# Context loaded a second time in 32-wide pieces and turned by VectorE, the bias added by GpSimd, u spread by transposes

## The edit

The context is loaded twice: as rows, with another order of tokens over the partitions, and in pieces of 32 floats laid out so that VectorE's 32x32 block transposes give the features-by-tokens form straight into the banks T0 and T1. The eight TensorE transposes of the context are gone. The bias matmul that opened each of h0 and h1 is gone; GpSimd adds b to x1b, the copy of x1 that is later added to h. u is spread by transposes instead of plain matmuls. Some orders change: scores of the next batch go ahead of the eT transposes, the low halves of the merged weight's first parts go behind the normalising of e, the low half of cT's second part goes behind the moments of y, and the similarity product waits for the halves of its inputs one by one.

```diff
+        ctx_blocks = sb("ctx_blocks", [P, NB, C, BLK])          # NB = 8, C = 4, BLK = 32
...
-            cv = ctx_in.rearrange("b (t p) d -> b p t d", p=P)
+            cv = ctx_in.rearrange("b (t j q) d -> b q t j d", j=TT, q=R)
+            cb = ctx_in.rearrange("b (t n) d -> b t (n d)", n=NB).rearrange("b t (m q k) -> b q t m k", q=R, k=BLK)
...
+            def load_blocks(b):
+                for q in range(R):
+                    sp.dma_start(ctx_blocks[q * BLK:(q + 1) * BLK].rearrange("t n c k -> t (n c) k"), cb[b, q])\
+                        .then_inc(blocks_loaded, 16)
+
+            def load_ctx(b):
+                for q in range(R):
+                    sp.dma_start(ctx_sb[q * BLK:(q + 1) * BLK], cv[b, q]).then_inc(ctx_loaded, 16)
...
                 if "att" in on and "xa" in on:
+                    wait_filled(sp, "cT1", i - 1)
+                    load_blocks(n)
                     sp.wait_ge(ctx_split, m + 1)
-                    sp.dma_start(ctx_sb[:], cv[n]).then_inc(ctx_loaded, 16)
+                    load_ctx(n)
...
                 if "pre" in on:
                     root("x", p)                                  # GpSimd
+                if "xa" in on:
+                    pool.wait_ge(x1b_copied, 16 * (m + 1))
+                    for t in range(TT):
+                        last = pool.tensor_tensor(x1b[:, t, :], x1b[:, t, :], b_rows[:], ALU.add)
+                    last.then_inc(x1b_ready, 1)
...
+                def turn_blocks(h):                               # VectorE
+                    bank = BANK[f"cT{h}"]
+                    dve.wait_ge(drained[bank], fill_number(f"cT{h}", i) - 1)
+                    for c in range(2 * h, 2 * h + 2):
+                        at = (c % 2) * S
+                        last = dve.transpose(ps[bank][:, at:at + S].rearrange("p (n t) -> p n t", t=BLK),
+                                             ctx_blocks[:, :, c, :])
+                    last.then_inc(filled[bank], 1)
...
                     last.then_inc(ew_rest_f, 1)
+                    dve.wait_ge(blocks_loaded, 16 * R * (n + 1))
+                    turn_blocks(0)
+                    turn_blocks(1)
                 if "xa" in on:
-                    dve.wait_ge(x1b_copied, 16 * (m + 1))
+                    dve.wait_ge(x1b_ready, m + 1)
                     add_features(0)
                     stats_y(0)
                 if "att" in on:
-                    psum_lo("cT", cT, cT_hi, 2, n, i)
+                    psum_lo("cT", cT, cT_hi, 2, n, i, (0,))
                 if "xa" in on:
                     add_features(1)
                     stats_y(1)
                     layernorm_moments("y", m)
+                if "att" in on:
+                    psum_lo("cT", cT, cT_hi, 2, n, i, (1,))
...
-                        last = pe.matmul(dst[:, t * P:(t + 1) * P], u[:, t:t + 1].to_broadcast([P, P]), ident[:],
-                                         start=True, stop=True)
+                        last = transpose(dst[:, t * P:(t + 1) * P], u[:, t:t + 1].to_broadcast([P, P]))
...
                     for t in range(TT):
-                        pe.matmul(claim(f"h{t}", i)[:], per_row[:].to_broadcast([P, P]), b_pair[:], start=True, stop=False)
-                        features(t, hqT, lambda c: parts(wqv2, ALL, c, ALL), False)
+                        claim(f"h{t}", i)
+                        features(t, hqT, lambda c: parts(wqv2, ALL, c, ALL), False, True)
...
-                if "att" in on:
-                    pe.wait_ge(ctx_loaded, 16 * (n + 1))
-                    turn("cT", lambda t, c: ctx_sb[:, t, c * P:(c + 1) * P], i)
```

More of the change, by code:

```diff
@@ L38 @@
 R = H // G
+BLK = 32
+NB = S // BLK
 EPS = 1e-5
@@ L96, in build @@
         b_sim_col = sb("b_sim_col", [P, 1])
-        b_pair = sb("b_pair", [P, D], F32R)
-        per_row = sb("per_row", [P, 1], F32R)
+        b_rows = sb("b_rows", [P, D])
         w2_col = sb("w2_col", [P, C])
@@ L189, in build @@
         prev_ready = {n: sem(f"prev_{n}") for n in ("xk", "xr")}
-        b_hi, b_ready, rest_ready = sem("b_hi"), sem("b_ready"), sem("rest_ready")
+        rest_ready, x1b_ready, blocks_loaded = sem("rest_ready"), sem("x1b_ready"), sem("blocks_loaded")
         split["hc"] = hc_ready
@@ L296, in step @@
                 if "att" in on:
[L297 to L300, removed]
+                    wait(sp, x1_done, n)
                     sp.dma_start(x_res[:], xv[n]).then_inc(x_res_loaded, 16)
                 if "att" in on and "xa" in on:
+                    wait_filled(sp, "cT1", i - 1)
+                    load_blocks(n)
                     sp.wait_ge(ctx_split, m + 1)
-                    sp.dma_start(ctx_sb[:], cv[n]).then_inc(ctx_loaded, 16)
+                    load_ctx(n)
                 if "ffn" in on:
@@ L312, in step @@
                         load_staged(k)
-                    sp.dma_start(ctx_sb[:], cv[0]).then_inc(ctx_loaded, 16)
+                    load_blocks(0)
+                    load_ctx(0)
                 if isinstance(i, int) and i == 0:
@@ L331, in _ @@
             pool.memset(prev[:, :, 0:1], 0.0).then_inc(consts_ready, 1)
-            pool.memset(x_res[:, 0, 0:1], 2.0 / P).then_inc(consts_ready, 1)
             pool.wait_ge(ident_zero, 1)
@@ L344, in _ @@
             pool.dma_start(w1_row[:], w_sim[0:D].partition_broadcast(P)).then_inc(small_loaded, 16)
-            pool.dma_start(x1[:, 0, :], b_qv.partition_broadcast(P)).then_inc(small_loaded, 16)
+            pool.dma_start(b_rows[:], b_qv.partition_broadcast(P)).then_inc(small_loaded, 16)
             pool.dma_start(b_sim_col[:], b_sim.partition_broadcast(P)).then_inc(small_loaded, 16)
-            pool.wait_ge(consts_ready, 6)
+            pool.wait_ge(consts_ready, 5)
             def root(n, b):
@@ L384, in step @@
                 if "xa" in on:
-                    pool.wait_ge(ctx_loaded, 16 * (m + 1))
+                    pool.wait_ge(ctx_loaded, 16 * R * (m + 1))
                     wait_filled(pool, "k1" if "ffn" in on else "sim", i)
@@ L400, in step @@
                     root("x", p)
+                if "xa" in on:
+                    if isinstance(m, int) and m == 0:
+                        pool.wait_ge(small_loaded, 7 * 16)
+                    pool.wait_ge(x1b_copied, 16 * (m + 1))
+                    for t in range(TT):
+                        last = pool.tensor_tensor(x1b[:, t, :], x1b[:, t, :], b_rows[:], ALU.add)
+                    last.then_inc(x1b_ready, 1)
                 if "att" in on:
@@ L436, in staged_hi @@
                     copy(dst[:, 2 * h:2 * h + 2, :], stage[n % len(stage)]).then_inc(w_hi, 1)
-            act.wait_ge(consts_ready, 6)
+            act.wait_ge(consts_ready, 5)
             copy(ub_sum[:], neg_shift[:])
@@ L512, in step @@
                     act.wait_ge(small_loaded, 7 * 16)
-                    copy(b_pair[:], x1[:, 0, :]).then_inc(b_hi, 1)
-                    copy(per_row[:], x_res[:, 0, 0:1]).then_inc(b_hi, 1)
                 if "ffn" in on:
@@ L568, in step @@
                     merged_hi(1)
[L569 to L572, removed]
                 if "pre" in on:
@@ L577, in step @@
                             .then_inc(drained[BANK[f"xT{h}"]], 1)
+                if "xa" in on:
+                    if "ffn" in on:
+                        wait_filled(act, "v1", i)
+                    merged_hi(2)
+                    merged_hi(3)
                 if isinstance(i, int) and i == -1:
@@ L741, in step @@
                             .then_inc(rest_ready, 1)
-                    dve.wait_ge(b_hi, 2)
-                    dve.tensor_tensor(b_pair[P // 2:, :], x1[P // 2:, 0, :], b_pair[P // 2:, :].bitcast(F32),
-                                      ALU.subtract).then_inc(b_ready, 1)
                 if "ffn" in on:
@@ L844, in step @@
                     merge(1)
-                    merged_lo(0)
-                    merged_lo(1)
                 if "att" in on:
@@ L851, in step @@
                     normalise("e", lambda t: e[:, t, :], lambda t: x1[:, t, :], n)
+                if "xa" in on:
+                    merged_lo(0)
+                    merged_lo(1)
                 if "xa" in on:
@@ L905, in _ @@
             ALL = slice(None)
-            pe.wait_ge(consts_ready, 6)
+            pe.wait_ge(consts_ready, 5)
             def turn_weights(n):
@@ L998, in weighted, with features @@
                     tokens_by(name, claim(name, i), source, lambda c: parts(wT[weights], ALL, c, ALL), t)
-                def features(t, lhs, rhs, stop):
+                def features(t, lhs, rhs, stop, start=False):
                     name = f"h{t}"
-                    tokens_by(name, ps[BANK[name]], lhs, rhs, t, False, stop)
+                    tokens_by(name, ps[BANK[name]], lhs, rhs, t, start, stop)
                 def feature_half(t):
@@ L1014, in similarity @@
                     for c in range(C):
+                        if t == 0 and c % 2 == 0:
```

(20 more changed lines are left out.)

## The program it belongs to

```python
x = x + attn(layernorm(x))              # 16 heads of 32, causal, q = k = v = layernorm(x)
x = x + xattn(layernorm(x), ctx)        # below
x = x + ffn(layernorm(x))               # token mix, sigmoid gate, squared relu

# xattn(e, c):  w1, w2, w3 = w_sim in three parts
Sim = (e @ w1)[:, :, None] + (c @ w2)[:, None, :] + einsum('bid,bjd->bij', e * w3, c) + b_sim
A = softmax(Sim, axis=2);  hq = einsum('bij,bjd->bid', A, c)
Batt = softmax(max(Sim, axis=2), axis=1)
hc = einsum('bi,bid->bd', Batt, e)[:, None, :]
return concatenate([e, hq, e * hq, e * hc], -1) @ W_qv + b_qv
```

## Where the time went without the edit

| what | value |
|---|---|
| time, median of 3 runs | 1887.97 us (1886.8 to 1888.04) |
| the profiled execution's own time | 1887.11 us |
| its span in the profile | 1885.4 us |
| TensorE busy | 1817.3 us (96%) |
| VectorE busy | 1381.7 us (73%) |
| ScalarE busy | 984.4 us (52%) |
| GpSimd busy | 631.2 us (33%) |
| TensorE busy in the 1600 us from 100 to 1700 | 1585.89 us, granted clock 1.00 |
| VectorE tensor_scalar, 128x256, mean | 411 ns |
| VectorE subtract 128x512 from SBUF (line 712), mean, area_m / area_k | 1713 / 693 ns |
| GpSimd add 128x512 (line 367), mean | 1506 ns |
| context load, 512 KB, issue to landing, median | 3.4 us |
| VectorE's wait for rstd before it normalises y | 0.82 us |

### One profiled run, no edit

The page is one execution under the profiler, slowest core; times in us unless marked ns, Lnnn a source line. Parts: engine busy times, 40 slices in busy tenths (PEclk is TensorE's granted clock), DMA queues, the critical chain, the costliest instruction groups (busy, mean ns, idle before and its releaser), DMA issues. The chain is left out here.

```text
span 1885.4 us, 40953 instructions
## 1 busy us (share of the span) xinstructions
PE 1817.3 (96%) x14960; PEld 1518.6 (81%) x14960; DVE 1381.7 (73%) x2867; ACT 984.4 (52%) x1716; POOL 631.2 (33%) x690
## 2 busy tenths in 40 slices
PE   5799999999999999999999999999999999999987
PEld 3588888888888888888888888888888888888876
DVE  3677777777777777777777777777777777777763
ACT  4465545565545565545565545465545465545442
POOL 2334333334333334233334233334233334233320
PEclk8899999999999999999999999999999999999998
DMA  6111110111110111110111110111110111110100
GB/s 210 48 46 56 44 43 35 47 54 56 44 47 30 50 50 56 44 49 29 50 50 56 44 54 24 50 50 56 44 56 22 53 47 56 44 56 22 46 18 17
DMA packets 44086, 92.08 MB, mean 49 GB/s; under 512 B 3488, under 2 KB 3488, under 8 KB 44064
## 3 DMA queue, kind: packets, MB, share of 16 engines
q1 hardware_dynamic: 43744, 91.24, 13.7%
q0 software_dynamic: 320, 0.53, 0.1%
HBM read 58.20 MB, written 16.78 MB: 40 GB/s over the span
## 5 line engine op out<-in xcount | busy, mean ns | idle before, releaser
L352 POOL TENSOR_TENSOR rstd<-var,neg_half 128x2 f32<-128x2 f32 x96 | 81.8, 852 | 612.2 <-DVE var L659 612.1
L360 POOL TENSOR_SCALAR_AFFINE_SELECT probs<-probs 128x512 f32<-128x512 f32 x256 | 156.6, 635 | 225.7 <-ACT probs L455 225.7
L420 ACT ACTIVATE area_m<-tmp 128x512 fp32r<-128x512 f32 x128 | 80.9, 632 | 282.9 <-DVE tmp L707 253.0
L455 ACT ACTIVATE probs<-ps_scores,neg_shift 128x1536 f32<-128x1536 f32 x128 | 196.8, 1538 | 0.6 <-PE ps_scores L945 0.6
L409 POOL TENSOR_TENSOR area_e<-tmp,area_e 128x512 fp32r<-128x512 f32 x64 | 81.3, 1290 | 269.8 <-ACT area_e L420 269.8
L895 PE MATMUL D<-wqv_hi,area_x 128*128 128x512 f32 x512 | 169.4, 392 | 0.0
L895 PE MATMUL D<-wqv_hi,area_e 128*128 128x512 f32 x512 | 166.1, 395 | 0.0
L420 ACT ACTIVATE area_k<-tmp 128x512 fp32r<-128x512 f32 x128 | 80.6, 630 | 142.5 <-DVE tmp L707 134.0
L726 DVE TENSOR_TENSOR x<-D,x1b 128x512 f32<-128x512 f32 x64 | 44.3, 692 | 109.7 <-PE D L895 109.7
L895 PE MATMUL T<-area_m,wkT_hi 128*128 128x256 f32 x512 | 98.6, 293 | 16.3 <-DVE area_m L644 14.1
L895 PEld LDWEIGHTS D<-wqv_hi,area_x 128*128 128x128 f32 x512 | 96.1, 188 | 21.1
(11 more groups left out here) (192 smaller groups left out, 4974.7 us busy)
## 6 DMA issues: line engine op xcount, KB each, us to landing
e<-in_x SPq DMA_DIRECT2D x32, 512.0 KB, 3.9
ctx_sb<-in_ctx SPq DMA_DIRECT2D x32, 512.0 KB, 3.4
x_res<-in_x SPq DMA_DIRECT2D x32, 512.0 KB, 4.6
x1b<-x SPq DMA_DIRECT2D x32, 512.0 KB, 3.3
out<-x SPq DMA_DIRECT2D x64, 256.0 KB, 2.0
wqv<-in_L_xattn_W_qv SPq DMA_DIRECT2D x4, 512.0 KB, 8.0
x1b<-in_L_ffn_W_k SPq DMA_DIRECT2D x1, 512.0 KB, 4.3
y<-in_L_ffn_W_k SPq DMA_DIRECT2D x1, 512.0 KB, 6.8
```

What stands on the lines that cost most here:

```text
L352: pool.tensor_tensor(rstd[n], var[n], neg_half[:], ALU.pow).then_inc(rstd_done[n], 1)
L360: last = pool.affine_select(out=diag, in_=diag, compare_op=ALU.is_ge, fill=0.0, base=0, pattern=[[0, R], [1, P]], channel_multiplier=-1)
L420: return act.activation(dst, src, ACT.Copy)
L455: act.activation(probs[:], ps_scores[:, :, 0:3 * P], ACT.Exp, bias=neg_shift[:], scale=SCALE)\
```

## Forecast, written ahead of the run

The prediction took TensorE to bound the kernel: 1888 us less 46 us of work taken from it, plus 7 us allowed for lateness and the start, about 1849 us, with a range of 1834 to 1873 us.

## Measured

Change in run time: -2.6%.

The changed kernel takes 1840.10 us (median of 4 runs, 1835.84 to 1840.27) against 1888.01 us for the kernel before. The ratio is 0.9741, with a 95% interval of 0.9724 to 0.9758: 2.6% faster, 48 us.

A forecast was written before the change was run, and what follows sets the result against it.

The forecast's parts named there:

- a warning: Step's tail: little slack; if VectorE comes to h1 late, TensorE waits for y by the same amount.
- The sum of what TensorE loses: TensorE, each of 32 batches: context transposes, bias matmuls and spreading of u together 1.45 us, 46 us in all.
- The context's part: TensorE: from the start of the eight context transposes to the next matmul, 0.79 us per batch saved.
- The bias: TensorE: two bias matmuls holding 0.23 us each, together 0.46 us per batch saved.
- u was taken as 0.2 us: TensorE: spreading u takes 0.45 us in four instructions; two expected as transposes, about 0.2 us less per batch.
- the allowance: Tail and start: 0.15 us per batch, 5 us, for lateness, plus some 2 us for the start, taken off the gain.
- The block transpose was priced at 411 ns: VectorE's tail: four 128x256 block transposes at tensor_scalar's 411 ns, about 1.6 us per batch, where it otherwise waited for h0.
- The way to a slower kernel: VectorE's tail: block transposes at 1.2 us each, some 2 us exposed per batch, about 1913 us; slower by over 0.2%: 0.12.
- GpSimd's adds slow VectorE: Two GpSimd adds of about 1.5 us slow VectorE (1713 against 693 ns), but waits there absorb most of it.
- The loads in small pieces: Context loads of 32 floats: slower than 3.4 us, but with most of a step to land.
- The new orders: eT transposes come later against the merged features, so ScalarE's and GpSimd's work behind them is closer to its need.

## Looking back

### Why the prediction was right

The main cause of the outcome, 1888.01 to 1840.10 us, is that TensorE issues 12 instructions fewer per step, in a part of the step in which it has no wait, and that VectorE and GpSimd do the moved work in time. With only the eight context transposes given back to TensorE the kernel took 1867.63 us (ratio 0.9894 against 0.9741, 28.9 us); with only the two bias matmuls given back it took 1854.11 us (15.5 us); with u spread by plain matmuls 1841.74 us (about 3 us). With the order of the work alone put back it took 1839.58 us, which is no difference. By the ratios these add up to 48.2 of 48.9 us.

The time lies in the predicted range of 1834 to 1873 us and 9 us below the 1849 us forecast: the gain was 48 us where 39 us were forecast. What was taken for lateness was 7 of these 9 us.

**TensorE bounds the part of the step that lost work.** The prediction took TensorE to bound the whole kernel, from a busy time of 1585.89 us in 1600 us, and for the work taken away it held: the step fell from 56.48 to 54.91 us, while VectorE's work in it rose from 42.8 to 46.0 us and GpSimd's from 19.6 to 22.1 us. The Trainium skill's page "Perfetto Trace Analysis" warns in its opening lines that busy time of matmuls is a bad measure of how close a kernel is to its limit, because they are pipelined. Here what TensorE waits for says the same as its busy share for the part of the step that lost work, which has no wait in either kernel: the one wait of a step that the profile names is 0.4 us for area_m, in both kernels, and it lies ahead of that part.

**At the end of the step TensorE and VectorE finish together**, and there the step is as long as VectorE's chain from h1 to y. The prediction has this only as a warning: if VectorE comes to h1 late, TensorE waits for y by the same amount. From the scores behind h1 to the y transposes are 4.09 us before and after, and in each run that put one part back; TensorE's own work there is some 0.09 us less in the kernel before. With the block transposes doubled VectorE's add of h1 came 0.65 us later and the stretch grew to 4.73 us, so the warning was right in kind. What the change takes from TensorE stands ahead of this stretch, so it came through in full. That work taken from TensorE within it would bring nothing follows from the lengths, and was not tried.

**The sum of what TensorE loses**, 0.79 + 0.46 + 0.2 = 1.45 us per batch, was right within a tenth; the trace shows 1.57 us in the step compared, 1.55 us in the mean of 29. The context's part was taken as 0.79 us and measured 0.94 us; 0.11 us of that is that the matmuls behind the run of transposes also take longer. The bias was taken as 0.46 us and measured 0.50 us. u was taken as 0.2 us and measured 0.12 us. The distance from one start to the next, and not the mean duration of a matmul (393 ns where the distance is 0.23 us), was the right price. Multiplied by 32 batches the sum gave 46 us against 48 us measured, closer than its terms, and that is partly luck: the terms were 0.1 us short, but only 30 of the 31 distances between batches shrank, and the last, where the pipeline runs empty, grew by 0.95 us.

**The mis-sized term is the allowance.** The prediction took off 0.15 us per batch for a tail in which VectorE comes late, and 2 us for the start, 7 us in all. Neither was there. VectorE starts h1's add 0.11 us after the scores behind h1, as before, though it had waited 1.00 us for h1 and now comes just in time; it ends y 0.13 us ahead of TensorE's use of it, against 0.14 us; and the first y transposes start 1.0 us earlier, in spite of the added loads. With the block transposes done twice, 0.81 us of the 1.47 us added were still hidden. With these 7 us left out the predicted sum would have been 1888 - 46 = 1842 us.

**The block transpose was priced at 411 ns**, by another operation of the same shape; it measured 427 ns, and four in a row cover 1.43 us. The way to a slower kernel, a block transpose of 1.2 us, was thus shut. Its arithmetic was sound in kind: of the 1.47 us that the doubled transposes added, 0.66 us per step came through, and the kernel took 1859.77 us. At 1.2 us each the four would have added some 3.4 us; less the 0.8 us of room that would be an estimate of 2.6 us exposed, where the prediction said 2 us. The Trainium skill's "Vector Engine (DVE) Microarchitecture Reference", in the section "The reshape front-end and per-opcode configuration", says that the 32x32 transpose sustains one element per cycle per lane. The trace has no clock of VectorE to test that with; it fits in so far as the transpose costs what a multiplication of 128x256 out of PSUM costs (427 against 424 ns).

**GpSimd's adds slow VectorE**, as predicted from the subtract of area_m in the kernel before (1713 against 693 ns), and the waits there absorb it: behind the four hc reductions VectorE had waited 1.75 us for ScalarE, and now it does not wait there. They went from a mean of 483 to 1001 ns, 2.1 us per step; without the adds they were at 482 ns again, and the kernel was slower all the same, by the two matmuls. The Trainium skill's "GPSIMD Engine Reference", section "Key points", says that GpSimd shares its SBUF interfaces with VectorE and contends with instructions that are in a 2-port perf mode or have two SBUF inputs. The trace agrees: the two reductions that lay under the adds, with both inputs in SBUF, went from 0.48 to 1.5 us each, while the adds from PSUM in the tail kept their 0.69 us beside a GpSimd operation. The block transposes kept their pace too: eight took 2.90 us in the run with them doubled, the last five beside a GpSimd operation. An operation with one tensor input in SBUF slowed too; whether it runs in such a mode no run here shows. The changed order puts the normalising of e under another GpSimd add, and it went from 535 to 1468 ns, while the subtract of area_m came out from under it and went from 1713 to 679 ns; with the old orders both were back (534 and 1720 ns). In the sum the two nearly cancel.

**The loads in small pieces** landed in time, as predicted. They took 5.4 us per 128 KB part, and their issue began at 879 us for a use at 927 us.

**The new orders** were given no gain and no loss of their own, beyond the allowance, and by themselves they are worth nothing measurable. They shorten TensorE's idle time ahead of y by 0.08 us, but y itself comes no earlier. Whether they would matter if VectorE's tail were longer was not tried.

### What to carry to other kernels

Where one engine has hardly a wait left in a step, price what leaves it by the distance between starts in the timeline, add what the engine loses on resuming behind it, and take the full sum over the steps; a mover that is slower than the engine it relieves costs nothing as long as it ends before its result is asked for. Measure the slack of the receiving engine by doing the moved work twice: here it was 0.8 us per step, so more than that moved the same way would have begun to cost.

Do not charge for lateness that no row shows: find the wait that the moved work will stand in (here VectorE's wait for h0 ahead of its add), and only charge what is longer than it. When an order is changed, ask whether the thing waited for comes earlier; here TensorE's idle time before y shrank by 0.08 us, but y came when VectorE's chain from h1 ended, as before, and nothing was won.

### What the runs showed of the hardware

A run of transposes on TensorE costs more than its own time: the twelve 512-column matmuls behind the eight context transposes took 2.92 us, and 2.81 us where they followed matmuls of their own kind.

Spreading u by float32 matmuls is four instructions per batch, and by transposes two, 0.45 against 0.29 us to the next start; 0.06 us of that are lost again in the transposes behind it (0.35 to 0.41 us).

Small pieces make DMA time dear. The added load moves 16.8 MB in pieces of 128 bytes: the hardware queue's packets went from 43744 to 178400, and its share of 16 engines' span from 13.7% to 20.7%. That is some 4133 engine-us for 91.24 MB before (45 us per MB) and some 1956 engine-us for the added 16.79 MB (116 us per MB), 2.6 times as dear per byte. The Trainium skill's "DMA: Bandwidth & Descriptors", section "Specifications", asks for transfers of at least 512 bytes for line rate; the trace agrees in direction. No run took the load out alone, but the four parts leave only 0.7 us of the gain unexplained, so it cost little here if anything.
